# Rotary products by permutation, normalisation on VectorE, and a new order of the joint feed-forward and self-attention stage in a two-layer decoder

## What was changed

- Layer 1's query and key products lose the rotated columns. DVE multiplies q and k by the sines into `rot`, PE multiplies `rot` with a 128x128 permutation, and DVE adds the result.
- DVE writes the parity-zeroed keys of layer 1 itself (POOL did it from `kT`).
- In both layers DVE does the softmax normalisation right after the reciprocal (POOL did it).
- In the joint stage the slots move: the output product of the older tile (`y`) from 5 to 3.2, the transposes `xT` of the newer one from 2 to 3.4, `x1T` from 10 to 7.7, and the FFN's down and `fc2` products from 17.5 to 15.9, ahead of the third score transposes (16.6).
- Cross-attention 0: the value products of one chunk after each chunk, in place of two chunks after every second. Cross-attention 1: two maximum jobs after every even chunk, in place of one after each.

```diff
+            self.at = {"xT": 2.4, "xT_sb": 3.2, "qk": 4.6, "v": 4.7, "y": 1.2, "y_sb": 2, "root": 3, "x1": 4.7,
+                       "x1T": 5.7, "x1T_sb": 6.7}        # layer 1; layer 0 keeps its slots
-        NQ = D if L0 else 2 * D
-        NKC = D if L0 else 2 * 128
+        NQ = D
+        NKC = D if L0 else 128
...
-               [(bank[1], self.wq, 4, 0), (bank[2], self.wq, 4, 4), (bank[0], self.wk, 2, 0)]
+               [(bank[1], self.wq, 4, 0), (bank[0], self.wk, 1, 0)]
...
+        if not L0:
+            yield at + 5.5
+            self.loaded(pe, i, "perm")
+            for n, (dst, src) in enumerate(((bank[2][:, :], self.rot[:, 0:512]), (bank[0][:, 128:256], self.rot[:, 512:640]))):
+                pe.wait_ge(s["sin_sb"], 2 * i + n + 1)
+                pe.matmul(dst, self.perm[:, :], src, start=True, stop=True).then_inc(s["rot_ps"], 1)
...
-            chain.link(nc.vector.tensor_tensor(by(rot[:, :]), by(bank[2][:, :]), tab(1, 8), ALU.mult))
+            nc.vector.tensor_tensor(by(rot[:, 0:512]), by(bank[1][:, :]), tab(1, 8), ALU.mult).then_inc(s["sin_sb"], 1)
             chain.link(nc.vector.tensor_tensor(by(qT), by(bank[1][:, :]), tab(0, 8), ALU.mult))
-            nc.vector.tensor_tensor(qT, qT, rot[:, :], ALU.add).then_inc(s["q_sb"], 1)
-            dve.wait_ge(s["q_sb"], i + 1)
             dve.wait_ge(s["v_ps"], i + 1)
-            chain.link(nc.vector.tensor_tensor(by(rot[:, 0:128]), by(bank[0][:, 128:256]), tab(3, 2), ALU.mult))
-            chain.link(nc.vector.tensor_tensor(by(k), by(bank[0][:, 0:128]), tab(2, 2), ALU.mult))
-            nc.vector.tensor_tensor(k, k, rot[:, 0:128], ALU.add).then_inc(s["k_sb"], 1)
+            nc.vector.tensor_tensor(by(rot[:, 512:640]), by(bank[0][:, 0:128]), tab(3, 2), ALU.mult)
+            for hh in range(2):
+                last = nc.vector.scalar_tensor_tensor(out=by(self.kz[:, hh, 0, :]), in0=by(bank[0][:, 0:128]),
+                                                      scalar=self.parity[:, hh:hh + 1], in1=tab(2, 2),
+                                                      op0=ALU.mult, op1=ALU.mult)
+            last.then_inc(s["sin_sb"], 1)
+            yield at + 6.2
+            dve.wait_ge(s["rot_ps"], 2 * i + 1)
+            nc.vector.tensor_tensor(qT, qT, bank[2][:, :], ALU.add).then_inc(s["q_sb"], 1)
+            dve.wait_ge(s["rot_ps"], 2 * i + 2)
+            for hh in range(2):
+                last = nc.vector.scalar_tensor_tensor(out=self.kz[:, hh, 0, :], in0=bank[0][:, 128:256],
+                                                      scalar=self.parity[:, hh:hh + 1], in1=self.kz[:, hh, 0, :],
+                                                      op0=ALU.mult, op1=ALU.add)
+            last.then_inc(s["kz_sb"], 1)
...
             nc.vector.reciprocal(self.rs[:, r, :], self.sm[:, r, :]).then_inc(s["rs_sb"], 1)
+            dve.wait_ge(s["rs_sb"], 4 * i + r + 1)
+            nc.vector.tensor_tensor(self.sc[:, r, :, :], self.sc[:, r, :, :],
+                                    self.rs[:, r, :].unsqueeze(2).to_broadcast([128, 8, SP_]), ALU.mult).then_inc(s["n_sb"], 1)
...
-        for r in range(4):
-            yield at + 10.5 + r * self.pace
-            pool.wait_ge(s["rs_sb"], 4 * i + r + 1)
-            nc.gpsimd.tensor_tensor(self.sc[:, r, :, :], ...)
...
-            yield 17.5
+            yield 15.9
             if first:
                 self.weights(pe, 6, 7)
...
+                        if last:
+                            jobs = (JS,) if k == JS else ()
+                        elif masked:
+                            jobs = range(k, min(k + 2, NJ)) if k % 2 == 0 else ()
+                        else:
+                            jobs = range(k, min(k + 1, NJ))
+                        for j in jobs:
...
-                        if k % 2 == 1:
-                            for back in (3, 2):
+                        for back in ((3, 2) if k % 2 == 1 else ()) if masked else (2,):
...
-    io["sa1_wq"] = np.concatenate([wq[:, by_j], wq[:, rot_q]], axis=1)
-    io["sa1_wk"] = np.concatenate([wk, wk[:, rot_k]], axis=1)
+    io["sa1_wq"], io["sa1_wk"] = wq[:, by_j], wk
+    io["perm"] = np.kron(np.eye(G), np.roll(np.eye(HD), HD // 2, axis=0)).astype(np.float32)
```

More of the change, by code:

```diff
@@ L354, in __init__ @@
         self.pace = 3 if layer == 0 else 2
+        if layer == 0:
+            self.at = {"xT": 1, "xT_sb": 2, "qk": 3, "v": 4, "y": 3, "y_sb": 5, "root": 6, "x1": 7, "x1T": 8, "x1T_sb": 9}
+        else:
+            self.at = {"xT": 2.4, "xT_sb": 3.2, "qk": 4.6, "v": 4.7, "y": 1.2, "y_sb": 2, "root": 3, "x1": 4.7,
+                       "x1T": 5.7, "x1T_sb": 6.7}
         L0 = layer == 0
-        NQ = D if L0 else 2 * D
-        NKC = D if L0 else 2 * 128
+        NQ = D
+        NKC = D if L0 else 128
         NVC = D if L0 else 128
@@ L384, in __init__ @@
             self.keep_bc = a.sb("keep_bc", [128, SP_])
-            self.rot = a.sb("rot", [128, 512])
+            self.rot, self.perm = a.sb("rot", [128, 5 * 128]), a.sb("perm", [128, 128])
             self.kmask = self.kmask_sb = None
-            self.loads |= {"mask": (self.mask_u8[:, :], io["mask"]),
+            self.loads |= {"mask": (self.mask_u8[:, :], io["mask"]), "perm": (self.perm[:, :], io["perm"]),
                            "wq": (self.wq[:, :, :], w("wq")), "wk": (self.wk[:, :, :], w("wk")),
@@ L397, in __init__ @@
         self.qT = a.sb("qT", [128, 4, 128])
-        self.kT = a.sb("kT", [128, KT, 128])
+        self.kT = a.sb("kT", [128, KT, 128]) if L0 else None
         self.kz = a.sb("kz", [128, 2, KT, 128])
@@ L420, in __init__ @@
                  "x1_sb", "x1T_ps", "x1T_sb", "xq_ps", "q32_sb", "qhi_sb", "qlo_sb", "chain_front",
-                 "chain_back", "xr_sb", "keep_ps", "keep_sb"]
+                 "chain_back", "xr_sb", "keep_ps", "keep_sb", "sin_sb", "rot_ps"]
         self.s = {n: a.sem(n) for n in names}
@@ L491, in tensor_front @@
         s, L0, bank, ident, at = self.s, self.layer == 0, self.bank, self.ident, self.front_at
-        yield at + 1
+        yield at + self.at["xT"]
         self.loaded(pe, i, "ident")
@@ L506, in tensor_front @@
             self.transposed(pe, self.x, bank[0], s["xT_ps"])
-        yield at + 3
+        yield at + self.at["qk"]
         self.loaded(pe, i, "wq", "wk")
@@ L519, in tensor_front @@
         mm.then_inc(s["qk_ps"], 1)
-        yield at + 4
+        yield at + self.at["v"]
         self.loaded(pe, i, "wv")
@@ L573, in tensor_back @@
         s, L0, at = self.s, self.layer == 0, self.back_at
-        yield at + 3
+        yield at + self.at["y"]
         self.loaded(pe, i, "wo")
@@ L581, in tensor_back @@
         mm.then_inc(s["y_ps"], 1)
-        yield at + 8
+        yield at + self.at["x1T"]
         pe.wait_ge(s["x1_sb"], i + 1)
@@ L598, in setup_vector @@
         nc.vector.memset(self.eps[:, :], 1e-5).then_inc(self.eps_ready, 1)
-        self.chain_front = Chain(dve, self.s["chain_front"], (0 if self.layer == 0 else 4) + 4 * 2, self.pad)
+        self.chain_front = Chain(dve, self.s["chain_front"], (0 if self.layer == 0 else 1) + 4 * 2, self.pad)
         self.chain_back = Chain(dve, self.s["chain_back"], 1, self.pad)
@@ L626, in vector_front @@
         if not L0:
-            yield at + 2
+            yield at + self.at["xT_sb"]
             dve.wait_ge(s["xT_ps"], i + 1)
@@ L630, in vector_front @@
         yield at + 5
-        self.loaded(dve, i, *(("bq", "bv") if L0 else ("rope",)), "causal")
+        self.loaded(dve, i, *(("bq", "bv") if L0 else ("rope", "parity")), "causal")
         dve.wait_ge(s["qk_ps"], i + 1)
@@ L652, in by @@
                 return ap.rearrange("p (r q) -> p r q", q=SP_)
-            rot, k = self.rot, self.kT[:, 0, :]
-            chain.link(nc.vector.tensor_tensor(by(rot[:, :]), by(bank[2][:, :]), tab(1, 8), ALU.mult))
+            rot = self.rot
+            nc.vector.tensor_tensor(by(rot[:, 0:512]), by(bank[1][:, :]), tab(1, 8), ALU.mult).then_inc(s["sin_sb"], 1)
             chain.link(nc.vector.tensor_tensor(by(qT), by(bank[1][:, :]), tab(0, 8), ALU.mult))
-            nc.vector.tensor_tensor(qT, qT, rot[:, :], ALU.add).then_inc(s["q_sb"], 1)
-            dve.wait_ge(s["q_sb"], i + 1)
             dve.wait_ge(s["v_ps"], i + 1)
-            chain.link(nc.vector.tensor_tensor(by(rot[:, 0:128]), by(bank[0][:, 128:256]), tab(3, 2), ALU.mult))
-            chain.link(nc.vector.tensor_tensor(by(k), by(bank[0][:, 0:128]), tab(2, 2), ALU.mult))
-            nc.vector.tensor_tensor(k, k, rot[:, 0:128], ALU.add).then_inc(s["k_sb"], 1)
+            nc.vector.tensor_tensor(by(rot[:, 512:640]), by(bank[0][:, 0:128]), tab(3, 2), ALU.mult)
[13 more added lines that the diff above has]
+            last.then_inc(s["kz_sb"], 1)
         def mask_and_maximum(r):
@@ L688, in vector_back @@
         chain.begin(i)
-        yield at + 5
+        yield at + self.at["y_sb"]
         dve.wait_ge(s["y_ps"], i + 1)
@@ L694, in vector_back @@
         self.norm.statistics(chain, 0, self.y[:, :])
```

(50 more changed lines are left out.)

## The computation

```python
# x = LN(x + block(x)), six times:
q, k, v = x @ Wq.T + bq, x @ Wk.T + bk, x @ Wv.T + bv        # L0 self-attention, causal, 32 key heads
out = softmax(causal(q k^T / 4)) @ v @ Wo.T + bo
q, k, v = x @ Wq, ctx @ Wk, ctx @ Wv                          # L0 cross-attention, 8 key heads
h = relu(x @ up) ** 2 @ down                                  # L0 FFN: shared part
h += (x @ fc1 @ expert) * sum(top2(x @ gate)) @ fc2           # and routed part; then LN * gamma + beta
Q, K, V = rope(x @ Wq), rope(x @ Wk), x @ Wv                  # L1 self-attention, 8 key heads
# rope(x1, x2) = (x1 * cos - x2 * sin, x1 * sin + x2 * cos), halves of 8 columns
q, k, v = x @ Wq.T, ctx @ Wk.T, ctx @ Wv.T                    # L1 cross-attention, masked, 8 key heads
delta = sum_e gates[e] * 4 * (x @ A[e].T @ B[e].T)            # L1 FFN: top 2 of 4 experts
```

## The kernel as it stood

| | |
|---|---|
| time, median of 3 (lowest to highest) | 2459.69 us (2459.06 to 2460.53) |
| profiled execution's span | 2459.3 us |

### Profiler output for the unedited kernel

How to read it: one execution, slowest core, us unless ns; L and a number is a source line. 1 busy time by engine, 2 the same in 40 slices (tenths; PEclk the granted TensorE clock), 3 DMA queues, 4 the chain that set the end, 5 groups by cost and what they waited for, 6 DMA issues and landing times. The chain is left out here.

```text
span 2459.3 us, 53848 instructions
## 1 busy us (share of the span) xinstructions
PE 2163.7 (88%) x22810; PEld 1302.2 (53%) x22810; DVE 1436.5 (58%) x2143; ACT 1140.3 (46%) x2351; POOL 133.7 (5%) x189
## 2 busy tenths in 40 slices
PE   6999999999995888888877888888769999999976
PEld 4667767667662333333345666666525455455443
DVE  4444344344346888888714444444467777777736
ACT  3333333343332888888831111111117777777741
POOL 0010011011010000000000000000000000000000
PEclk9999999999996999999988999999769999999997
DMA  7665545555534434354221021000033343334210
GB/s 272 199 168 164 193 151 179 173 164 174 162 108 90 86 96 119 82 132 93 53 98 29 19 58 22 19 19 11 13 71 75 58 89 78 72 77 92 49 36 30
DMA packets 149665, 238.20 MB, mean 97 GB/s; under 512 B 77466, under 2 KB 91474, under 8 KB 149426
## 3 DMA queue, kind: packets, MB, share of 16 engines
q1 hardware_dynamic: 149426, 234.78, 35.6%
HBM read 152.74 MB, written 79.07 MB: 94 GB/s over the span
## 5 line engine op out<-in xcount | busy, mean ns | idle before, releaser
L1628 DVE TENSOR_REDUCE xa_mxp<-xa_mps 128x2 f32<-128x1000 f32 (+1 forms) x704 | 785.9, 1146 | 194.8 <-PE xa_mps L1485 142.6
L1604 ACT ACTIVATE xa_p<-xa_sps 128x448 f32<-128x448 f32 (+1 forms) x1536 | 750.9, 540 | 288.4 <-PE xa_sps L1538 276.0
L1524 PE MATMUL xa_ops<-xa_p,xa_v 128*32 128x224 f32 (+1 forms) x4608 | 277.4, 359 | 0.0
L215 PE MATMUL kv_vps<-kv_whi,kv_chi 128*128 128x256 f16 (+1 forms) x768 | 212.7, 277 | 1.7 <-ACT kv_vout L251 1.4
L215 PE MATMUL kv_vps<-kv_whi,kv_clo 128*128 128x256 f16 (+1 forms) x768 | 212.2, 276 | 2.1 <-issue 2.1
L215 PE MATMUL kv_vps<-kv_wlo,kv_chi 128*128 128x256 f16 (+1 forms) x768 | 212.2, 276 | 0.0
L1538 PE MATMUL xa_sps<-xa_qst,xa_kst 50*128 50x224 f16 (+3 forms) x1536 | 178.2, 263 | 38.1 <-ACT xa_p L1604 37.1
L1538 PE MATMUL xa_sps<-fw_qst,fw_kst 50*128 50x224 f16 (+3 forms) x1536 | 180.5, 265 | 30.1 <-ACT xa_p L1604 29.0
L289 DVE SCALAR_TENSOR_TENSOR kv_klo<-kv_kps,kv_khi 128x500 f16<-128x500 f32 x96 | 65.2, 679 | 228.7 <-ACT kv_khi L242 228.7
L1485 PE MATMUL xa_mps<-fw_kst,fw_qst 48*128 48x500 f16 (+3 forms) x768 | 152.8, 411 | 38.2 <-PEq L43 27.7
L1524 PEld LDWEIGHTS xa_ops<-xa_p,xa_v 128*32 128x32 f32 (+1 forms) x4608 | 123.2, 110 | 113.1 <-issue 35.1
(11 more groups left out here) (170 smaller groups left out, 2769.0 us busy)
## 6 DMA issues: line engine op xcount, KB each, us to landing
kv_ctx<-in_ctxT SPq DMA_DIRECT2D x64, 750.0 KB, 9.2
scr_v<-kv_vout SPq DMA_DIRECT2D x32, 824.0 KB, 6.5
scr_k<-kv_khi SPq DMA_DIRECT2D x64, 375.0 KB
xa_v<-scr_v SPq DMA_DIRECT2D x24, 824.0 KB, 5.1
scr_k<-kv_klo SPq DMA_DIRECT2D x32, 375.0 KB
fw_kst<-scr_k SPq DMA_DIRECT2D x32, 281.2 KB, 4.8
xa_kst<-scr_k SPq DMA_DIRECT2D x32, 281.2 KB, 4.7
fw_kst<-scr_k SPq DMA_DIRECT2D x16, 562.5 KB, 6.2
```

The lines of the kernel that those rows point to most:

```text
L215: mm = pe.matmul(self.vps[m % self.NB][0:rows, 0:256], c[:, k, m * CH:m * CH + rows], w[:, k, 256:512], start=(t == 0 and k == 0), stop=(t ...
L1524: mm = pe.matmul(ops[32 * c:32 * c + 32, 0:QG], v[u][0:n, (k * G + 4 * h + c) * VS:(k * G + 4 * h + c) * VS + 32], p[0:n, unit % PR, s * Q ...
L1604: nc.scalar.activation(p[0:rows, n % PR, :], sps[n % SR][0:rows, 0:QP], ACT.Exp).then_inc(p_sb, 1)
L1628: return nc.vector.tensor_reduce(dst, src, AX.X, ALU.max)
```

## Measured

Faster: a run takes 5.5% less time than it did.

The kernel after takes 2323.54 us (median of 4 runs, 2320.04 to 2325.24) against 2459.38 us before, measured beside it: ratio 0.9447, 95% interval 0.943 to 0.9463. That is 136 us less, where 100 us less had been forecast; the time lies in the stated range.

The account below looks back on a forecast made before the run. The prediction took TensorE's in-order queue to bound the joint stage (PE busy 365 of 440 us). It summed 2460 − 60 − 30 − 8 to about 2362 us and predicted 2360 us, range 2315 to 2412.

Parts of the forecast that it names:

- Query and key products halved, permutation added: Joint stage: halved products about 37 us less, permutation products about 9 us more, net 28 us less.
- Waits of 60 us, of which 45 go and 13 come back: Joint stage: PE's waits shrink by 45 us; the rotation's crossing between VectorE and PE returns some 13 us.
- two named waits: Joint stage: PE idle for GpSimd's normalised scores, 38.2 us, and for the second layer norm before a tile's transposes, 21.4 us.
- The rotation's crossing: Joint stage: rotation goes from VectorE to PE and back before the scores, costing some 13 us.
- The granted clock: not in the sum: Joint stage: the prediction has no term for the clock and gives it no size.
- The normalisation moves to the idle VectorE and part of GpSimd's wait goes: Joint stage: part of the 45 us expected off the waits, from PE's 38.2 us wait for GpSimd's scores.
- First stage: 8 us less: First stage: VectorE's normalisation has less detour but VectorE also feeds the projection; 8 of PE's 25.1 us wait go.
- Cross-attention 0: half of its 60 us of waits, 30 us: First cross-attention: value products after each chunk fill waits for ScalarE's exponentials; VectorE and ScalarE busy, so half, 30 us.
- Cross-attention 1: nothing, as PE is busy 98% of the time: Second cross-attention: PE-bound at 529 of 540 us; pairing maximum jobs removes no work, counted zero.
- The way to a slower kernel that was named: Paired jobs stall 1 us or more in 32 half-windows, rotation eats joint gains; near 2470 us, chance of slower 0.03.

## Review

### Why the prediction was right in direction and 36 us short

The main cause of the 136 us is the joint feed-forward and self-attention stage, 96 us, and in it the new order of PE's queue. With the shorter products alone the kernel became 20 us shorter; the other 76 us of the stage are the order, as the place of the normalisation is worth nothing under it. Undone by themselves, its two moves cost 35 us (down product, 2358.44 us) and 39 us (self-attention's slots, 2362.68 us), against 2323.54. The forecast was 100 us less, of which this stage had 60. Its steps:

- *Query and key products halved, permutation added: 28 us less.* PE's busy time says 31.2 + 7.1 - 12.9 = 25.4 us. Right. Made alone, this shortened the kernel by 20 us (2440.39 us), as the rotation's detour over VectorE and back left PE waiting 1.83 us a round; a wait of 0.60 us that went and a down product of 7.99 us in place of 8.63 made up for part of that.
- *Waits of 60 us, of which 45 go and 13 come back: 32 us.* PE's idle time in the stage fell from 113.4 (544 - 430.6) to 72.8 us (448 - 375.2), 41 us net. Of the two named waits 64.2 us became 7.1. The rotation's crossing cost 10.4 us in place of 13 (2.5 ahead of its second product, 7.9 ahead of the scores, where ScalarE's copy of the values is held up behind it). The down product's new place brought a wait that had not been forecast, for the squared hidden values (10.5 us, 1.7 before). Right in kind, 9 us too small.
- *The granted clock: not in the sum.* This is the step that failed, by about 30 us. Of the 55.4 us by which PE's busy time fell, 25.4 are the products; the other 30 lie on unchanged work, 20 of them on two products. Each stood behind a gap (2.97 and 5.50 us) and ran its start at 1.2 GHz (a grant of 0.50 over the first 2.6 us of the first of them), with a mean grant of 0.69 and 0.81 over the product. With the gaps merely filled with unused products, and every wait kept, the kernel before fell by 28 us, to 2432.07. The stage's granted clock, 0.90 over most of it in the table before, was there to be read and was not read as a cost of its own. With 9 us from the waits and 3 us too many for the products, this makes the 36 us.

The Trainium skill, page "TensorE: Matmul & The Clock Gate", section "Part 1: The HAM clock gate", says that the array's clock is halved after PE has idled and comes back once it has been busy again, and that this gate grants one of two levels, never between. The rows agree: 5.21 against 3.60 us for one and the same product, with a grant of 0.50 at its start, 1.00 at its end and 0.69 as the mean over both. The same page's section "Why this matters for your kernels" advises against idle gaps between bursts of products; the new order takes two of them out of each round, and the granted clock over the stage went from 0.87 to 0.95.

- *The normalisation moves to the idle VectorE and part of GpSimd's wait goes.* That the wait goes was right, the reason half wrong. In layer 1 the place of the normalisation is worth nothing: back on GpSimd, the new order took 2322.35 us. Back at its old slot, with the normalisation on VectorE, the down product left PE waiting 4.77 us of the 5.50. GpSimd was the last link of a chain that begins on PE: the expert product, VectorE's router step that waits for it, then in VectorE's queue the squared hidden values, the fourth strip's mask and maximum and only then the third strip's sums, and the scaling (1.12 us on GpSimd, 0.69 on VectorE). What covers the chain is the down product, set into it; the 1.25 us that PE now waits ahead of that product is for the squared hidden values, a link of the same chain.
- *First stage: 8 us less.* Nothing clear of noise: 1.9 us between the two profiles, while two kernels that kept GpSimd's normalisation there ended the stage as early as the kernel after (780.1 and 780.9 us, against 780.3). PE's wait of 25.1 us for GpSimd became one of 24.3 us for VectorE: the same mistake, in layer 0.
- *Cross-attention 0: half of its 60 us of waits, 30 us.* It was 29 us, in part by luck. The waits that PE shows did not halve but fell by 55 us, nearly all, and PE's busy time rose by 20.5, which the forecast had not put down. It had named the busy VectorE and ScalarE as the limit; both are now busy for 86 and 85% of the stage, and which engine bounds it is not shown.
- *Cross-attention 1: nothing, as PE is busy 98% of the time.* It was 10 us. That share hid waits: a weight load held up for exponentials shows as idle time of PEld (122.9 us) and not of PE. With two maximum jobs in a row it is 101.6 us. The way to a slower kernel that was named, banks still being reduced, is real: those waits grew by 11.6 us, where the forecast had 32 us or more in its slow case. (That case comes to 2454 us by its own terms, 2460 + 32 - 30 - 8 with nothing from the joint stage, and not to 2470.) With single jobs put back the kernel took 2333.09 us, so the pairing is worth the 10 us; how much of it is the covered wait is not shown.

### What to carry to other kernels

Read the granted clock by product, not only by stage: work of one shape that is slower in one place of a round than elsewhere, behind a gap, puts a price on the gap beyond its length, here 1.5 to 1.6 us for each of the two. Before a wait is put down to the engine that ended it, follow the chain back one round of the queues; if it begins on the waiting engine itself, a faster last link gains little (0.7 of 5.50 us a round here), and other work set into the gap gains most of it (a wait of 1.25 us was left). A PE that is busy 98% can still wait: look at the idle time of its weight loads, and let a run say what it costs.

### What the runs showed that had not been expected

Behind the gap of 2.97 us the mean grant over a product was 0.69; in the round after, whose longest gap is 1.25 us, it was 1.00 over the same product. PE doing 30 useless small products a round made the kernel 28 us shorter. And value products issued one chunk at a time showed 0.59 us each in the timeline, against 0.96 us for two chunks together.
